# K and V projections of a graph layer: float32 products against three products of fp32r halves, with the bias as a fourth

### What is the reference?

```python
def _transformer_conv(x, edge_index, Wq, bq, Wk, bk, Wv, bv, Wskip, bskip):
    src, dst = (edge_index[0], edge_index[1])      # 53125 edges, sorted by dst
    q = (x @ Wq + bq).reshape(n, H, D)             # n = 3125, H = 4, D = 64
    k = (x @ Wk + bk).reshape(n, H, D)
    v = (x @ Wv + bv).reshape(n, H, D)
    alpha = jnp.sum(q[dst] * k[src], axis=-1) / jnp.sqrt(jnp.float32(D))
    m = jax.ops.segment_max(alpha, dst, num_segments=n)
    ex = jnp.exp(alpha - m[dst])
    denom = jax.ops.segment_sum(ex, dst, num_segments=n)
    a = ex / (denom[dst] + 1e-16)
    out = jax.ops.segment_sum(a[..., None] * v[src], dst, num_segments=n)
    return out.reshape(n, H * D) + x @ Wskip + bskip
...
xl = _layernorm(x, axis=-1)
x = x + graph_layer(xl)        # the convolution above, two layer norms, a feed-forward of 256-1024-256
x = x + mixture(_layernorm(x)) # 8 experts of three 256x256 products each, weighted by a softmax
```

### What does the change do?

The transposed tile and the weights are each split into a high half (rounded to fp32r) and a low half (what remains, rounded to fp32r). The product is high x low + low x high + high x high, for two chunks of 128, and one more product with a matrix of ones adds the bias, whose high and low half lie in rows 0 and 32 of `bkvs`: seven fp32r products of 512 columns in place of two float32 ones. ScalarE makes the high half of a tile in a second pass over PSUM, and takes the product out of PSUM to `kvst` (two passes); VectorE makes the low half and no longer adds the bias. The weights are split once at the start, ScalarE the high and VectorE the low half. TensorE transposes two tiles ahead. The places of some table work move by two tiles (15 to 17, 17 to 19, 13 to 15, 16 to 18, 18 to 20).

```diff
-        bkv = sb("bkv", [BP, 2 * HID])
+        wkvh, wkvl = [sb(n, [P, KC, 2 * HID], F32R) for n in ("wkvh", "wkvl")]
+        bkv = sb("bkv", [P, 2 * HID])
+        bkvs = sb("bkvs", [P, 2 * HID], F32R)
+        xth, xtl = [sb(n, [P, 3, HID], F32R) for n in ("xth", "xtl")]
...
-        AT_COUNT, AT_TILES, AT_TABLES, AT_ROWS = 4, 6, 15, 17
-        AT_RECORDS, AT_FIRSTS, AT_INDEX, AT_RELATIVE, AT_PLACES, AT_ENDS = 2, 5, 7, 13, 16, 18
+        AT_COUNT, AT_TILES, AT_TABLES, AT_ROWS = 4, 6, 17, 19
+        AT_RECORDS, AT_FIRSTS, AT_INDEX, AT_RELATIVE, AT_PLACES, AT_ENDS = 2, 5, 7, 15, 18, 20
...
@@ scalar
-            act.dma_start(bkv[:, 0:HID], io["L0_gnn_bk"].partition_broadcast(BP)).then_inc(s_bkv, 16)
-            act.dma_start(bkv[:, HID:2 * HID], io["L0_gnn_bv"].partition_broadcast(BP)).then_inc(s_bkv, 16)
+            act.wait_ge(s_bz, 1)
+            for r in (0, 32):
+                act.dma_start(bkv[r:r + 1, 0:HID], io["L0_gnn_bk"].partition_broadcast(1)).then_inc(s_bkv, 16)
+                act.dma_start(bkv[r:r + 1, HID:2 * HID], io["L0_gnn_bv"].partition_broadcast(1)).then_inc(s_bkv, 16)
 
             def part(t):
                 act.wait_ge(s_tr, t + 1)
+                if t >= 3:
+                    act.wait_ge(s_pr, t - 2)
+                nc.scalar.activation(xth[:, t % 3, :], psT[t % 2][:, 0:HID], ACT.Copy)
                 nc.scalar.activation(acc[:, t, 0:HID], psT[t % 2][:, 0:HID], ACT.Copy).then_inc(s_xt, 1)
 
+            def row(t):
+                b = t % KVB
+                act.wait_ge(s_pr, t + 1)
+                if t >= KVB:
+                    act.wait_ge(s_kvo[b], 16 * (t // KVB))
+                nc.scalar.activation(kvst[:, b, HALFW:HALFW + HID], psKV[t % 3][:, 0:HID], ACT.Copy)
+                nc.scalar.activation(kvst[:, b, 0:HALFW].rearrange("p (h e) -> p h e", h=H)[:, :, 0:D],
+                                     psKV[t % 3][:, HID:2 * HID].rearrange("p (h d) -> p h d", h=H), ACT.Copy).then_inc(s_row, 1)
+
+            act.wait_ge(s_wkv, 32)
+            nc.scalar.activation(wkvh[:, :, :], wkv[:, :, :], ACT.Copy).then_inc(s_whi, 1)
+            part(0)
+            part(1)
+            act.wait_ge(s_pad, 2)
             for t in range(NB):
-                part(t)
+                if t + 2 < NB:
+                    part(t + 2)
+                row(t)
...
@@ tensor
             def products(t):
                 pe.wait_ge(s_xt, t + 1)
+                pe.wait_ge(s_low, t + 1)
                 if t >= 3:
                     pe.wait_ge(s_row, t - 2)
                 for k in range(KC):
-                    last = nc.tensor.matmul(psKV[t % 3][:, :], acc[:, t, k * P:(k + 1) * P], wkv[:, k, :],
-                                            start=(k == 0), stop=(k == KC - 1))
-                last.then_inc(s_pr, 1)
+                    at = slice(k * P, (k + 1) * P)
+                    nc.tensor.matmul(psKV[t % 3][:, :], xth[:, t % 3, at], wkvl[:, k, :], start=(k == 0), stop=False)
+                    nc.tensor.matmul(psKV[t % 3][:, :], xtl[:, t % 3, at], wkvh[:, k, :], start=False, stop=False)
+                for k in range(KC):
+                    nc.tensor.matmul(psKV[t % 3][:, :], xth[:, t % 3, k * P:(k + 1) * P], wkvh[:, k, :], start=False, stop=False)
+                nc.tensor.matmul(psKV[t % 3][:, :], onesr[:, :], bkvs[:, :], start=False, stop=True).then_inc(s_pr, 1)
 
             pe.wait_ge(s_const, 4)
             rows(0)
-            pe.wait_ge(s_wkv, 32)
+            rows(1)
+            pe.wait_ge(s_wlo, 4)
             for t in range(NB):
-                if t + 1 < NB:
-                    rows(t + 1)
+                if t + 2 < NB:
+                    rows(t + 2)
                 products(t)
...
@@ vector
+            nc.vector.memset(bkv[:, :], 0.0).then_inc(s_bz, 1)
...
-            def rows(t):
-                b = t % KVB
-                dve.wait_ge(s_pr, t + 1)
-                if t >= KVB:
-                    dve.wait_ge(s_kvo[b], 16 * (t // KVB))
-                nc.vector.tensor_tensor(kvst[:, b, HALFW:HALFW + HID], psKV[t % 3][:, 0:HID], bkv[:, 0:HID], ALU.add)
-                nc.vector.tensor_tensor(kvst[:, b, 0:HALFW].rearrange("p (h e) -> p h e", h=H)[:, :, 0:D],
-                                        psKV[t % 3][:, HID:2 * HID].rearrange("p (h d) -> p h d", h=H),
-                                        bkv[:, HID:2 * HID].rearrange("p (h d) -> p h d", h=H), ALU.add).then_inc(s_row, 1)
+            def low(t):
+                dve.wait_ge(s_xt, t + 1)
+                if t >= 3:
+                    dve.wait_ge(s_pr, t - 2)
+                nc.vector.tensor_tensor(xtl[:, t % 3, :], acc[:, t, 0:HID], xth[:, t % 3, :], ALU.subtract).then_inc(s_low, 1)
+
+            def halves():
+                dve.wait_ge(s_const, 4)
+                nc.vector.tensor_copy(onesr[:, :], ones[:, 0:1].broadcast_to([P, P])).then_inc(s_wlo, 1)
+                dve.wait_ge(s_whi, 1)
+                nc.vector.tensor_tensor(wkvl[:, :, :], wkv[:, :, :], wkvh[:, :, :], ALU.subtract).then_inc(s_wlo, 1)
+                dve.wait_ge(s_bkv, 64)
+                nc.vector.tensor_copy(bkvs[:, :], bkv[:, :]).then_inc(s_wlo, 1)
+                dve.wait_ge(s_wlo, 3)
+                nc.vector.tensor_tensor(bkvs[32:33, :], bkv[32:33, :], bkvs[32:33, :], ALU.subtract).then_inc(s_wlo, 1)
...
-            dve.wait_ge(s_bkv, 32)
-            dve.wait_ge(s_pad, 2)
+            halves()
+            low(0)
+            low(1)
...
-                rows(t)
+                if t + 2 < NB:
+                    low(t + 2)
```

More of the change, by code:

```diff
@@ L156, in project @@
         s_xn, s_tr, s_xt, s_pr, s_row = sem("s_xn"), sem("s_tr"), sem("s_xt"), sem("s_pr"), sem("s_row")
+        s_bz, s_whi, s_wlo, s_low = sem("s_bzero"), sem("s_whi"), sem("s_wlo"), sem("s_low")
         s_vf, s_vs = sem("s_vf"), sem("s_vs")
@@ L456, in query_rows @@
                 nc.vector.tensor_copy(bqs[:, :], bqf[:, :]).then_inc(s_const, 1)
-                nc.vector.tensor_copy(onesr[:, :], ones[:, 0:1].broadcast_to([P, P]))
                 dve.wait_ge(s_const, 8)
```

### What did one profiled run look like?

How to read it: one execution, slowest core, us unless ns; L and a number is a source line. 1 busy time by engine, 2 the same in 40 slices (tenths; PEclk the granted TensorE clock), 3 DMA queues, 4 the chain that set the end, 5 groups by cost and what they waited for, 6 DMA issues and landing times. The chain is left out here.

```text
span 1346.7 us, 24097 instructions
## 1 busy us (share of the span) xinstructions
PE 1184.4 (88%) x6835; PEld 923.3 (69%) x6835; DVE 1063.1 (79%) x2557; ACT 797.3 (59%) x2505; POOL 921.2 (68%) x883
## 2 busy tenths in 40 slices
PE   7989788877778777777777999998999999999998
PEld 3445555555555555555555888897989999999898
DVE  7848999999999989899987799758566656565555
ACT  1266988887777877778773565455433444434442
POOL 3367677777777777777773777667664766766764
PEclk9999999999999999999998999999999999999999
DMA  7488887887787777777733011010000000000002
GB/s 230 144 249 262 263 239 227 236 237 231 222 238 225 235 230 221 233 222 237 216 87 117 25 39 29 28 46 8 17 16 9 25 4 21 22 3 17 1 12 84
DMA packets 74072, 175.39 MB, mean 130 GB/s; under 512 B 11501, under 2 KB 36652, under 8 KB 73946
## 3 DMA queue, kind: packets, MB, share of 16 engines
q0 software_dynamic: 37632, 124.28, 32.2%
q1 hardware_dynamic: 34641, 48.25, 10.7%
q10 hardware_dynamic: 1672, 1.33, 0.3%
HBM read 159.91 MB, written 13.91 MB: 129 GB/s over the span
## 5 line engine op out<-in xcount | busy, mean ns | idle before, releaser
L687 POOL DMA_INDIRECT ring<-kv_rows,k_srcI x464 | 463.8, 1000 | 163.4 <-issue 115.5
L757 ACT ACTIVATE ring<-ring 128x64 f32<-128x64 f32 x1800 | 435.7, 336 | 0.9
L1290 POOL TENSOR_TENSOR wm<-k_gf,wm 128x512 fp32r<-128x512 f32 (+2 forms) x224 | 259.1, 1160 | 143.9 <-DVE wm L1791 143.9
L1389 ACT ACTIVATE k_gf<-psF,k_scT 128x512 f32<-128x512 f32 (+2 forms) x224 | 162.1, 725 | 252.2 <-PE psF L1560 243.4
L1791 DVE CAST wm<-k_gf 128x512 fp32r<-128x512 f32 (+2 forms) x224 | 159.9, 721 | 155.5 <-ACT k_gf L1389 155.5
L777 PE MATMUL psQ<-k_q,ohT 128*128 x1392 | 204.8, 280 | 79.3 <-issue 77.1
L807 PE MATMUL psA<-ring,oh 128*128 128x260 f32 x912 | 243.8, 391 | 1.8 <-DVE k_acc L1016 1.3
L777 PEld LDWEIGHTS psQ<-k_q,ohT 128*128 128x128 bf16 x1392 | 120.0, 98 | 135.9 <-issue 111.0
L982 DVE TENSOR_TENSOR prod<-psQ,ring 128x512 f32<-128x512 f32 x232 | 157.3, 678 | 29.1 <-DMA ring<-kv_rows,k_srcI 26.6
L807 PEld LDWEIGHTS psA<-ring,oh 128*128 128x128 f32 x912 | 158.8, 194 | 20.6 <-ACT ring L757 3.0
L1022 DVE TENSOR_REDUCE alpha<-prod 128x8 f32<-128x512 f32 x232 | 155.8, 672 | 0.2
(11 more groups left out here) (283 smaller groups left out, 2545.3 us busy)
## 6 DMA issues: line engine op xcount, KB each, us to landing
ohT<-step_destinations SPq DMA_DIRECT2D x29, 512.0 KB, 5.4
ring<-kv_rows,k_srcI POOLq DMA_INDIRECT x464, 3.8
kv_rows<-kvst SPq DMA_DIRECT2D x25, 260.0 KB, 2.4
we<-in_L_ffn_W SPq DMA_DIRECT2D x16, 256.0 KB, 2.7
residual<-qst SPq DMA_DIRECT2D x25, 128.0 KB, 3.5
xs<-in_x SPq DMA_DIRECT2D x2, 1024.0 KB, 8.7
resin<-residual SPq DMA_DIRECT2D x4, 512.0 KB, 4.4
we<-in_L_ffn_Wo SPq DMA_DIRECT2D x8, 256.0 KB, 2.7
```

What stands on the lines that cost most here:

```text
L687: nc.gpsimd.indirect_dma_start(out=ring[:, LT * (j % CP) + k, j // CP:j // CP + 2, :].rearrange("p t e -> p (t e)"), out_offset=None, in_= ...
L757: last = nc.scalar.activation(row[:, 0:D], row[:, 0:D], ACT.Copy, scale=row[:, D:HW_])
L1290: nc.gpsimd.tensor_tensor(low[:, i % 2, m, 0:w], gf[:, n % 4, 0:w], high[:, i % 2, m, 0:w], ALU.subtract).then_inc(s_gl, 1)
L1389: nc.scalar.activation(gf[:, n % 4, 0:cols(g)], ps, ACT.Relu, bias=bias, scale=scale).then_inc(s_ev, 1)
```

### How fast was the old version?

| | |
|---|---|
| time, median of 3 runs | 1350.77 us (1348.11 to 1351.21) |
| profiled execution: time, span | 1348.46 us, 1346.7 us |
| mean granted TensorE clock | 0.986 |
| busy over the span: PE, DVE, ACT, POOL | 88%, 79%, 59%, 68% |
| PE, DVE, ACT busy from 17 to 27 us | 9.86, 9.37 and 1.87 of 10 us |
| PE, DVE, ACT busy from 27 to 45 us | 18.00, 15.60 and 3.45 of 18 us |
| PE, DVE, ACT busy from 56 to 69.7 us | 12.11, 10.11 and 4.35 of 13.7 us |
| VectorE product of 128x512 float32 with two operands (L982) | 678 ns |
| VectorE bias additions of a tile (L406, L407), 128x256 each | 405 and 410 ns |
| two ScalarE copies to `k_fwd` (L306), at 59.16 us | 0.86 us |

### Faster or slower?

About level: a run takes 0.33% more time than it did.

The changed kernel takes 1354.17 us (median of 37 runs, 1349.23 to 1359.12) against 1349.58 us for the kernel before (median of 37, 1341.86 to 1355.61). The ratio is 1.0033, 95% interval 1.0024 to 1.0043: slower by 4.5 us. The profiled execution took 1350.23 us with a span of 1348.4 us; single executions scatter by more than the effect (1349.23 to 1359.12 us), so the two profiles are read only for where time goes inside the first stage.

What follows compares the result with a forecast made beforehand. TensorE was taken to pace the first stage: 3.2 us gained by the products, less 2 at the start and 1 at the flag copies, about nothing (0.5 us gained). Forecast 1349.8 us, between 1345 and 1354 us.

Steps and rivals of the forecast that it cites:

- The step that failed: First stage, ScalarE: four passes of about 0.38 us a tile, 1.5 us, fit under TensorE's 1.80 us.
- Pace of the products: First stage, TensorE: seven fp32r products take 1.6 us, a tile 1.80 instead of 1.94 us; 3.2 us gained over some 23 tiles.
- VectorE was a limit: First stage: VectorE loses 0.4 us of work a tile, might shorten table work by some tenths, but was not the limit.
- The start: First product waits for low halves of weights and first tile and for bias halves: about 3 us late, 2 us lost.
- ScalarE at the end of the stage: Four tiles also carry 0.86 us of flag copies, three before the last store; ScalarE's passes don't fit: about 1 us lost.
- The rival that the prediction named: ScalarE's four passes don't hide under 1.80 us: 2.15 us a tile, stage 5 us longer, about 1357 us; chance of slower 0.17.
- That the stage counts in full: First gather waits for the last row store, so first-stage gain or loss moves everything behind it by about as much.

### Why was the prediction wrong?

**The main cause.** ScalarE issues a block of eight DMA loads after tile 3. In the kernel before, only the copy of a transposed tile stood behind them. The change put ScalarE's copies of the finished rows and the high half of the next tile, and through it VectorE's low half, behind that block. With the eight loads issued by SyncE and nothing else changed, the first gather of the second stage starts 4.63 us sooner (72.19 for 76.82 us) and the kernel takes 1348.71 us: 0.9992 of the kernel before (0.9978 to 1.0007), where the change as made has 1.0033 (1.0024 to 1.0043). The two intervals don't overlap. The same move in the kernel before gains 0.39 us at the first gather and nothing that can be measured at the end (0.9997, 0.9981 to 1.0013), so neither the loads' transfers nor their new, earlier place gives the 4.63 us by itself. The loads were there before; what is new is who waits behind them.

**How the block reaches TensorE.** ScalarE does nothing else for 5.47 us while it issues, and VectorE stands for 4.42 us in front of its low half of tile 6. TensorE has halves for tiles 4 and 5 and works on until 27.6 us, so its lead of two tiles covers more than half of the block; then it stands for 2.65 us. The low half of tile 6 is ready at 29.57 us, which is 1.9 us of that. The last 0.7 us come from the order of the work: TensorE transposes tile 8 before it multiplies tile 6, and VectorE normalises tile 8 only behind the low half of tile 6. After the gap the granted clock falls from 1.00 to 0.50, 1.2 GHz, from 30.6 to 34.0 us, with products 0.43 us apart instead of 0.23. From tile 5 to tile 8 the kernel takes 4.4 us more than with the loads on SyncE: 2.9 in standing and 1.5 at the lower clock (tile 7 follows tile 6 after 4.48 us, and after 2.97 where the clock stayed up).

**The step that failed.** The prediction counted ScalarE by its passes over data: four of 0.38 us for a tile, 1.5 us, which fit under the pace of TensorE. That is right as far as it goes (the pace is 1.84 us), but the issuing of DMAs stood in the sum at nothing, without a reason. It isn't in ScalarE's busy time: from 23 to 28 us of the changed kernel that is 0.00 of 5 us. The trace of the kernel before shows it as a gap of 3.16 us in front of the copy at 20.63 us, with the queue's own rows inside it, 3.5 us from the first to the last. When an engine becomes a step of the chain, its gaps must be asked for what filled them. The runs put 4.63 us in the place of that nothing. Its size couldn't be read from the trace of the kernel before, since the issuing was 2.5 us longer after the change and the lower clock came on top; that the block would now hold three engines could.

**Pace of the products.** Forecast 1.80 us a tile against 1.94, measured 1.84: 0.10 us a tile, 2.3 us over 23 tiles in place of 3.2. The rate of the fp32r product was right (0.23 us for 512 columns), but the second product of a tile starts 0.31 us after the first, so the seven take 1.70 us (from 38.63 to 40.33 us) and not 1.6, and the transposes in front of them 0.14 us.

**VectorE was a limit.** The prediction had VectorE relieved by 0.4 us a tile and not the limit. The pace that was gained is lost again behind it. With the eight loads on SyncE, 21 tiles (3 to 24) take 47.20 us against 47.39 in the kernel before: 0.2 us gained where 21 times 0.10 are 2.1. In that kernel TensorE stands for a normalised tile for 1.11, 0.32 and 1.67 us, each time while VectorE makes tables of the edges or the query weights; in the kernel before it stood once behind VectorE, for 1.12 us. The difference is 2.0 us. The likely reason, which no run tried: the change lets TensorE transpose two tiles ahead instead of one, but VectorE normalises no further ahead than before, so one tile of slack between the two is gone.

**The start.** Forecast 3 us late at the first product and 2 us lost; measured 2.76 us late and 1.6 us at tile 3. Making the bias halves later brought the first product 0.9 us forward and the first gather not at all (72.23 against 72.19 us), so the first product doesn't set this loss. VectorE comes to the statistics of the next tiles only behind the halves of the weights, GpSimd makes the inverse roots of the variances from them, and VectorE stands for 0.91 us for these roots before it normalises tile 4, at 17.50 us with the loads on SyncE and at 17.78 us with the bias halves later as well; that this sets the loss is the likeliest reading, and wasn't tried alone.

**ScalarE at the end of the stage.** Forecast 1 us lost in the four tiles in which ScalarE also makes two copies of flags (0.86 us in the kernel before). ScalarE waited 0.17 us for the last product before it copied the last tile, so it had caught up by then, and nothing of it shows in TensorE's starts: the tiles with the flag copies follow one another at 1.84 us, and the last two, which have no transposes, at 1.71 and 1.62 us.

**The rival that the prediction named**, four passes that don't fit and a pace of 2.15 us, did not occur: the pace is 1.84 us. The slower outcome came by another way.

**That the stage counts in full** was right. The kernel before, with a delay put on ScalarE, had its first gather 13.9 us late and took 1.0104 (1.0079 to 1.0128) of the time, 14.0 us more (10.7 to 17.3). The changed kernel is 5.6 us late at the first gather and 4.5 us slower (3.2 to 5.8), which agrees. Of the 5.6 us, 4.63 are the block of loads. The 0.98 us that remain, where the prediction had about nothing, are the late start (1.4 us at tile 3 with the loads on SyncE), less 2.1 us gained by the pace, plus 1.9 us lost again, for the most part behind VectorE, less 0.2 us from the last tile to the gather. That the rest of the sum came out within a microsecond is partly luck: it had too much for the pace, for the start and for the flag copies, and nothing for the waits behind VectorE.

**What stays open.** The issuing itself took 6.0 us from its first row to its last after the change (22.33 to 28.35) and 3.5 us before. It isn't the form of the loads: with the variances' loads elsewhere the next two in order took 1.57 and 1.87 us. It isn't the changed kernel as such: with the block after tile 1 it took 3.3 us. In the two stretched cases the store of 624 KB of edge records was issued within 0.2 us of the block's first load (at 22.46 and 22.33 us; 22.91 and 22.77 us), in the unstretched ones (the kernel before, the same with the delay, the block after tile 1) it was issued more than 1 us before the block or after it. That points to the transfers in flight, but no run took the store away. How much of the 4.63 us hangs on the stretch is open too. After tile 1 the unstretched block added 2.8 us to TensorE's waiting and brought the lower clock, but there VectorE's edge records stand right behind it. After tile 3, issuing that is 2.5 us shorter could have closed nearly all of the 2.65 us gap (an estimate, by subtraction); no run had it so.

The Trainium skill, "DMA: Bandwidth & Descriptors", section "Issuing engines are not separate DMA queues", says that DMAs of several engines interleave on the same 16 DMA engines and that spreading them saves only the sequencer's issue time, "which is usually small relative to the DMA itself". The trace agrees with what is saved, and here the saving isn't small: moving the issuing to SyncE gave back 4.63 of the 5.61 us at the first gather, and all that can be measured in the time. That the loads share the same 16 DMA engines, no run here tests.

### What carries over to other kernels?

When work moves to an engine that has time to spare, look not at its busy share but at what it does in its gaps: DMA issues stand in its order and are not in its busy time. Here 3.5 to 6.0 us of them, which cost 0.3 to 0.4 us while the engine was hardly on the chain, cost 4.6 us once VectorE and TensorE waited behind it; SyncE, which only moves data here, issued them at no cost that could be measured. Compare a lead with the longest block in front of it: two tiles of 1.84 us don't cover 6.0 us. And when one engine is let run a tile further ahead, its supplier must run further ahead too, or the supplier's side work shows up as gaps.

### What did the runs show of the hardware that was not expected?

- A DMA issue on ScalarE's queue took 0.23 to 0.6 us in most rows, but 1.57 and 1.87 us for loads of 1 KB (with the variances' loads elsewhere), and 3.78 us for two of 8 KB together (in the changed kernel), when two loads of 256 KB and a store of 624 KB had just been issued.
- The granted clock stayed at 1.00 through a gap of 2.65 us of TensorE, and fell to 0.50 only after it was at work again, from 30.6 to 34.0 us; around a gap of 1.66 us at the same place it stayed at 1.00. With 0.99 us less of waiting, that kernel's first gather came 2.03 us sooner.
- fp32r products of 512 columns, each with its own weight load, start 0.23 us apart, and a float32 pass of the same size 0.43 us apart: seven against four bring a tile from 1.94 to 1.84 us.
